# A graph network on one core: preparation rearranged, row numbers computed inside the first layer, sums and norms of the last convolution in place and norms later on ScalarE

## What was changed

In the preparation, two one-hot loops of VectorE read lane numbers in float16 instead of float32. For 36 of the 50 groups of four chunks, ScalarE now builds the one-hot matrices of keys (`same_h`) as relu(1 - |lane - key|) from the moment the keys are known, and TensorE uses 28 groups of these between the steps of the first one-hot loop; VectorE builds the last 14. In the second one-hot loop ScalarE builds one of the two lane matrices for 132 of the 200 chunks, as relu(weight - weight * |lane - destination|). A running sum made of nine shifted additions becomes one scan instruction; it and its store are placed ahead of the block of small start values. The window bits and the lane weights are computed earlier. The computation of the row numbers (`row_of`) after the running sum leaves the preparation: it is spread over steps 3 to 16 of layer 0 on VectorE and stored at step 25; gathers of layer 0 wait for `prep` instead of `row_of_made`.

In layer 4 and the final stage, `mid` and `x_in` become two buffers of the same use: the inputs are loaded into the buffer, the sum is written over them, and the norm reads it there, so that two groups of each kind can be under way. In layer 4, ScalarE's `norm_f` and `norm_p` move from ahead of the messages and the plain group's activation to behind them, and VectorE's `low_p` moves ahead of `conv_p`. `split_weights` of layers 0 to 2 moves from step 10 to step 40.

```diff
+SAME_ACT, SAME_EVERY = 36, 7
+SAME_EARLY = CHUNKS // SAME_EVERY
+LANES_FIRST = 24
...
+def lanes_by_act(c):
+
+    return c >= LANES_FIRST and c % QUAD != QUAD - 1
...
+        def norm_rows(kind, i):
+
+            return (mid, x_in)[i % 2][:, kind, :, :]
...
             def load_x_f(k):
-                wait(sp, f_mid, k)
-                sp.dma_start(x_in[:, 0, :, :], group_rows(x_slots, k)).then_inc(x_f_loaded, 16)
+                if k >= 2:
+                    sp.wait_ge(f_out, fused(LAST, k - 2) + 1)
+                sp.dma_start(norm_rows(0, k), group_rows(x_slots, k)).then_inc(x_f_loaded[k % 2], 16)
 
             def load_x_p(j):
-                wait(sp, p_mid, j)
-                sp.dma_start(x_in[:, 1, :, :], group_rows(x_slots, group_of(j))).then_inc(x_p_loaded, 16)
+                if j >= 2:
+                    sp.wait_ge(p_out, unit(LAST, j - 2) + 1)
+                sp.dma_start(norm_rows(1, j), group_rows(x_slots, group_of(j))).then_inc(
+                    x_p_loaded[j % 2], 16)
...
+                    if s == 0 and k == FUSED // 2:
+                        sp.wait_ge(row_of_made, 1)
+                        sp.dma_start(row_of.rearrange("(p t) o -> p (t o)", t=TILES), rows_i).then_inc(row_of_stored, 16)
...
-            pool.wait_ge(row_of_made, 1)
+            pool.wait_ge(prep, 1)
...
+                if c % SAME_EVERY == SAME_EVERY - 1:
+                    taken_nodes(c // SAME_EVERY)
...
+            for k in range(SAME_EARLY, FUSED):
+                taken_nodes(k)
...
+            def lanes_off(k):
+                wait(act, same_hot, k - 1)
+                for c in range(QUAD):
+                    i = k * QUAD + c
+                    last = nc.scalar.activation(same_off[:, k % 2, c * P:(c + 1) * P], lane_f, ACT.Abs,
+                                                bias=neg_key[:, i:i + 1])
+                last.then_inc(same_far, 1)
+
+            def keep_same(k):
                 act.wait_ge(same_hot, k + 1)
                 nc.scalar.copy(same_all[:, k * QUAD:(k + 1) * QUAD, :].rearrange("p c j -> p (c j)"),
                                same_h[:, k % 2, :]).then_inc(same_kept, 1)
+
+            act.wait_ge(keys_made, 1)
+            lanes_off(0)
+            for k in range(SAME_ACT):
+                if k + 1 < SAME_ACT:
+                    lanes_off(k + 1)
+                act.wait_ge(same_far, k + 1)
+                wait(act, same_used, k - 1)
+                wait(act, same_kept, k - 1)
+                nc.scalar.activation(same_h[:, k % 2, :], same_off[:, k % 2, :], ACT.Relu, bias=ones[:, 0:1],
+                                     scale=-1.0).then_inc(same_hot, 1)
+                if k > 0:
+                    keep_same(k - 1)
+            for k in range(SAME_ACT - 1, FUSED):
+                keep_same(k)
+
+
+            act.wait_ge(lanes_known, 1)
+            by_act = [c for c in range(CHUNKS) if lanes_by_act(c)]
+
+            def lane_off_of(i):
+                c = by_act[i]
+                wait(act, lanes_made, i - QUAD + 1)
+                nc.scalar.activation(lane_off[:, i % QUAD, :], lane_f, ACT.Abs, bias=neg_lane[:, c:c + 1]).then_inc(
+                    lanes_far, 1)
+
+            lane_off_of(0)
+            for i, c in enumerate(by_act):
+                if i + 1 < len(by_act):
+                    lane_off_of(i + 1)
+                act.wait_ge(lanes_far, i + 1)
+                act.wait_ge(hot_used, CHUNKS + c - 3)
+                nc.scalar.activation(hot_lane[:, c % 4, 1, :], lane_off[:, i % QUAD, :], ACT.Relu,
+                                     bias=at_lane[:, c:c + 1], scale=neg_weight[:, c:c + 1]).then_inc(lanes_made, 1)
+            act.wait_ge(hot_used, 2 * CHUNKS)
+            act.wait_ge(lanes_known, 2)
+            nc.scalar.copy(tile_sum, ps_b[:, 1, 0:TILES]).then_inc(row_sums_kept, 1)
+            nc.scalar.copy(lane_sum, ps_d[:, 1, 0:TILES]).then_inc(row_sums_kept, 1)
...
-                    last = nc.scalar.activation(to[:, t, :], mid[:, kind, t, :], ACT.Identity,
+                    last = nc.scalar.activation(to[:, t, :], norm_rows(kind, i)[:, t, :], ACT.Identity,
                                                 bias=ln_bias[:, kind, t:t + 1], scale=ln_rstd[:, kind, t:t + 1])
...
                         if 0 < k < PLAIN:
                             dev_p(m - 1)
                     high_f(n)
-                    if s == LAST:
-                        if k > 1:
-                            norm_f(n - 2)
-                        if 0 < k < PLAIN:
-                            norm_p(m - 1)
...
                         high_p(m + 1)
                     if plain and s < LAST:
                         rows_p_out(m, ps_b)
+                    if s == LAST:
+                        if k > 1:
+                            norm_f(n - 2)
+                        if 0 < k < PLAIN:
+                            norm_p(m - 1)
                     activate_f(n)
...
             for c in range(CHUNKS):
                 wait(dve, hot_used, c - 3)
                 V.tensor_scalar(hot_tile[:, c % 4, :], tile_h, free_t[:, c:c + 1], None, ALU.is_equal)
-                V.tensor_scalar(hot_lane[:, c % 4, 0, :], lane_f, free_p[:, c:c + 1], None,
+                V.tensor_scalar(hot_lane[:, c % 4, 0, :], lane_h, free_p[:, c:c + 1], None,
                                 ALU.is_equal).then_inc(hot_made, 1)
+
+            def sums_up_to(of):
+
+                v(V.tensor_tensor_scan(running, all_ones, of, 0.0, ALU.mult, ALU.add))
+
+            v(V.memset(all_ones, 1.0))
+            v(V.memset(wide[4][:, 0:P], 0.0))
+            dve.wait_ge(hot_used, CHUNKS)
+            sums_up_to(ps_a[:, 0, 0:TILES])
+            v(V.tensor_copy(totals, running[:, TILES - 1:TILES]), totals_made)
+            dve.wait_ge(offsets_made, 1)
+            v(V.tensor_copy(offset, ps_a[:, 1, 0:1]))
+            v(V.scalar_tensor_tensor(out=wide[0], in0=running, scalar=offset, in1=node_no, op0=ALU.add,
+                                     op1=ALU.add), free_made)
 
 
             v(V.tensor_tensor(starts[:, 0:2], first_slot[:, 0:2], upto_col, ALU.subtract))
...
-            def run_up(base):
-
-                a, b = running
-                for i in range(9):
-                    by = 1 << i
-                    v(V.tensor_tensor(b[:, base:], a[:, base:], a[:, base - by:base + TILES - by], ALU.add))
...
+            for i in range(6, -1, -1):
+                by = float(1 << i)
...
-            for k in range(FUSED):
-                wait(dve, same_used, k - 1)
-                wait(dve, same_kept, k - 1)
+            for k in range(SAME_ACT, FUSED):
+                dve.wait_ge(same_used, k - 1)
+                dve.wait_ge(same_kept, k - 1)
                 for c in range(QUAD):
                     i = k * QUAD + c
-                    last = V.tensor_scalar(same_h[:, k % 2, c * P:(c + 1) * P], lane_f, key_c[:, i:i + 1], None,
+                    last = V.tensor_scalar(same_h[:, k % 2, c * P:(c + 1) * P], lane_h, key_c[:, i:i + 1], None,
                                            ALU.is_equal)
                 last.then_inc(same_hot, 1)
 
...
             for c in range(CHUNKS):
                 wait(dve, hot_used, CHUNKS + c - 3)
                 V.tensor_scalar(hot_tile[:, c % 4, :], tile_h, dst_t[:, c:c + 1], None, ALU.is_equal)
-                V.tensor_scalar(hot_lane[:, c % 4, 0, :], lane_f, dst_p[:, c:c + 1], at_tile[:, c:c + 1],
-                                ALU.is_equal, ALU.mult)
-                V.tensor_scalar(hot_lane[:, c % 4, 1, :], lane_f, dst_p[:, c:c + 1], at_lane[:, c:c + 1],
-                                ALU.is_equal, ALU.mult).then_inc(hot_made, 1)
+                last = V.tensor_scalar(hot_lane[:, c % 4, 0, :], lane_h, dst_p[:, c:c + 1], at_tile[:, c:c + 1],
+                                       ALU.is_equal, ALU.mult)
+                if not lanes_by_act(c):
+                    last = V.tensor_scalar(hot_lane[:, c % 4, 1, :], lane_h, dst_p[:, c:c + 1], at_lane[:, c:c + 1],
+                                           ALU.is_equal, ALU.mult)
+                last.then_inc(hot_made, 1)
...
+            dve.wait_ge(lanes_made, sum(lanes_by_act(c) for c in range(CHUNKS)))
+            V.memset(tmp[:, :], 0.0).then_inc(lanes_known, 1)
+            dve.wait_ge(row_sums_kept, 1)
+            v(V.tensor_scalar(is_dst, tile_sum, 0.0, None, ALU.is_gt))
             dve.wait_ge(starts_summed, 1)
-            v(V.tensor_tensor(running[0][:, base:], ps_c[:, 1, 0:TILES], is_dst, ALU.subtract))
-            sums = run_up(base)
-            v(V.tensor_copy(totals, sums[:, base + TILES - 1:base + TILES]), totals_made)
+            v(V.tensor_tensor(row_at, ps_c[:, 1, 0:TILES], is_dst, ALU.subtract))
+            sums_up_to(row_at)
+            v(V.tensor_copy(totals, running[:, TILES - 1:TILES]), totals_made)
             dve.wait_ge(offsets_made, 2)
             v(V.tensor_copy(offset, ps_a[:, 1, 1:2]))
```

(158 more changed lines are left out.)

48 lines of the change are left out of this document (13 added, 35 removed).

## The program it belongs to

```python
def conv(x, e, src, dst, W, b):
    m = relu(x[src] + e)
    return relu((x + segment_sum(m, dst, N)) @ W + b)

x0 = x
for i in range(4):
    x = conv(x, e, src, dst, W_conv[i], b_conv[i])
    e = relu(e @ W_edge[i] + b_edge[i])
    x = batch_norm(x, gamma[i], beta[i])
x = conv(x, e, src, dst, W_conv[3], b_conv[3]) + x0
x = layernorm(x0 + x)
x = layernorm(x + relu(x @ W + segment_sum((x @ M)[src], dst, N)))
```

## Where the time went without the edit

| what | before |
|---|---|
| time, median of 3 (lowest to highest) | 5157.1 us (5149.41 to 5158.82) |
| the profiled execution: its own time, its span | 5155.71 us, 5154.0 us |
| TensorE matmul busy | 4495.5 us (87%) |
| VectorE busy | 3906.7 us (76%) |
| ScalarE busy | 3116.1 us (60%) |
| GpSimd busy | 2243.1 us (44%) |
| DMA moved | 1129.13 MB, 219 GB/s |
| granted TensorE clock, mean | 0.957 |

### Its profile

The page is one execution under the profiler, slowest core; times in us unless marked ns, Lnnn a source line. Parts: engine busy times, 40 slices in busy tenths (PEclk is TensorE's granted clock), DMA queues, the critical chain, the costliest instruction groups (busy, mean ns, idle before and its releaser), DMA issues.

```text
span 5154.0 us, 81419 instructions
## 1 busy us (share of the span) xinstructions
PE 4495.5 (87%) x27711; PEld 3848.6 (75%) x27711; DVE 3906.7 (76%) x8457; ACT 3116.1 (60%) x5092; POOL 2243.1 (44%) x2231
## 2 busy tenths in 40 slices
PE   5366999998999998999999999987777776998987
PEld 2115888887888887888887888876666665888876
DVE  8996767666888887888878888868877875555554
ACT  0204667665777775777766777756666664445454
POOL 0205777775555542222213222213222221677776
PEclk9698999999999999999999999999998998999999
DMA  0105888885777766777767777766766664455553
GB/s 23 50 1 195 302 301 305 306 304 206 256 258 257 255 237 213 255 256 257 256 210 237 256 256 256 258 216 228 247 238 241 246 242 164 158 173 173 174 168 131
DMA packets 360064, 1129.13 MB, mean 219 GB/s; under 512 B 65713, under 2 KB 92050, under 8 KB 359394
## 3 DMA queue, kind: packets, MB, share of 16 engines
q1 hardware_dynamic: 257154, 862.14, 47.3%
q0 software_dynamic: 102496, 261.75, 16.5%
HBM read 655.05 MB, written 468.60 MB: 218 GB/s over the span
## 4 chain that ended last, share of the span: by engine, by line
PE 47%; POOL 20%; DVE 13%; issue 11%; ACT 7%; DMA 2%; SPq 0%; DVEq 0%; POOLq 0%; ACTq 0%
PE ps_c L383 8%; PE ps_c L385 8%; PE ps_c L384 8%; POOL got L652 7%; POOL out_nodes L712 7%; PE ps_a L827 6%; PE ps_b L857 6%; PE ps_d L834 5%; POOL rows_p L652 3%; POOL rows_f L652 3%; PE ps_b L834 3%; ACT res_p L1216 2%; ACT res_f L1216 1%; DVE zp_low L1777 1%; DVE mid L1851 1%
## 5 line engine op out<-in xcount | busy, mean ns | idle before, releaser
L652 POOL DMA_INDIRECT got<-nodes,src_row x1000 | 1042.7, 1043 | 2140.0 <-PE ps_b L857 1569.7
L857 PE MATMUL ps_b<-same,got 128*128 128x128 f32 x4800 | 593.3, 277 | 35.5 <-DMA got<-nodes,src_row 16.6
L857 PEld LDWEIGHTS ps_b<-same,got 128*128 128x128 f32 x4800 | 565.2, 193 | 41.4 <-issue 28.0
L1171 ACT ACTIVATE out_f<-ps_c,bias 128x512 f32<-128x512 f32 x500 | 343.6, 689 | 387.3 <-PE ps_c L385 387.1
L383 PE MATMUL ps_c<-zf_high,wc_high 128*128 128x512 f32 x1000 | 436.1, 436 | 6.6 <-DVE zf_low L1770 6.6
L1128 ACT CAST zf_high<-z_f 128x512 fp32r<-128x512 f32 x500 | 299.3, 622 | 214.1 <-DVE z_f L1755 212.0
L383 PE MATMUL ps_c<-zp_high,wc_high 128*128 128x512 f32 x980 | 412.0, 420 | 18.3 <-DVE zp_low L1810 14.9
L1784 DVE BATCH_NORM_STATS2 stats<-out_f 128x6 f32<-128x504 f32 x400 | 273.3, 685 | 189.0 <-ACT out_f L1171 188.9
L384 PE MATMUL ps_c<-zf_low,wc_high 128*128 128x512 f32 x1000 | 413.1, 413 | 0.0
L385 PE MATMUL ps_c<-zf_high,wc_low 128*128 128x512 f32 x1000 | 412.3, 412 | 0.0
L834 PE MATMUL ps_b<-ident,out_p 128*128 128x128 f32 x1920 | 260.1, 280 | 169.1 <-ACT out_p L1162 169.1
(11 more groups left out here) (343 smaller groups left out, 11673.5 us busy)
## 6 DMA issues: line engine op xcount, KB each, us to landing
nodes<-res_f SPq DMA_DIRECT2D x250, 512.0 KB
rows_f<-nodes SPq DMA_DIRECT2D x250, 512.0 KB, 5.4
nodes<-res_p SPq DMA_DIRECT2D x245, 512.0 KB, 2.7
rows_p<-nodes SPq DMA_DIRECT2D x245, 512.0 KB
edge_t<-e_out SPq DMA_DIRECT2D x200, 512.0 KB, 3.3
ein<-edge_t SPq DMA_DIRECT2D x200, 512.0 KB, 5.4
x_in<-x_slots SPq DMA_DIRECT2D x99, 512.0 KB, 4.4
ein<-in_edge SPq DMA_DIRECT2D x50, 512.0 KB, 7.5
```

The costliest lines, as they stand in the source:

```text
L652: nc.gpsimd.indirect_dma_start(out=to, out_offset=None, in_=table, in_offset=bass.IndirectOffsetOnAxis(ap=index, axis=0)).then_inc(done, 16)
L857: last = nc.tensor.matmul(ps_b[:, h, c * P:(c + 1) * P], got[:, n % 3, c, h * P:(h + 1) * P], same[:, c, :], start=True, stop=True)
L1171: nc.scalar.activation(out_f[:, ho, :], ps_c[:, ho, :], ACT.Relu, bias=bias[:, ho:ho + 1]).then_inc(f_active, 1)
```

## Measured

Run time went down by 4.8%.

| | before | after |
|---|---|---|
| time, median | 5156.3 us (5149.4 to 5158.8) | 4908.9 us (4908.5 to 4910.0) |
| ratio, 95% interval | | 0.9523 [0.9506, 0.9539] |
| profiled span | 5154.0 us | 4908.2 us |
| GpSimd's first gather of layer 0 | at 413.96 us | at 317.31 us |
| granted TensorE clock, mean | 0.957 | 0.972 |

The change takes 247 us (4.8%) off the time. Cut at the same events in both traces (first gather of layer 0; first and last square root of the batch norms; first sum of the final stage), the spans differ by 245.8 us: preparation 96.7 less, layer 0 1.4 less, layers 1 to 3 0.2 more, layer 4 150.7 less, final stage 2.7 more.

The account below looks back on a forecast made before the run. The prediction took VectorE to bound the preparation and a chain of waits through ScalarE's norms to bound layer 4. Its terms, 115 - 10 + 125 = 230 us less, gave 4927 us, range 4865 to 4995.

Parts of the forecast that it names:

- 115 us less in the preparation: Preparation, ahead of layer 0: shorter VectorE chain, after some loss in waits between three engines, saves 115 us.
- 10 more in layer 0: Layer 0: moved row numbers cost VectorE about 25 us; it has room, but bursts hold its chain, so 10 us added.
- 125 less in layer 4: Layer 4: ScalarE's normed rows leave the chain of waits, saving 2.5 us in each of 50 steps, 125 us.
- steps of 14.7 us: Layer 4: steps fall from 17.2 to 14.7 us, with VectorE, about 14 us of work a step, as next limit.
- The chain that the prediction followed: Layer 4: chain of waits of a 17.2 us step, with normed rows of 1.97 us plain and about as much fused.
- about 40 were said: Second one-hot loop of the preparation: about 40 us less, leaving an estimated 105 to 115 us.
- the row numbers 25 (25): Preparation, behind the second one-hot loop: about 25 of the 40 us of row numbers leave the chain.
- the limit of that loop: Second one-hot loop: ScalarE's two instructions per chunk become the new limit, at an estimated 105 to 115 us.
- 20 us for float16 lanes in the first loop: First one-hot loop of the preparation: float16 takes an estimated 20 us from VectorE's chain.
- the key matrices: Preparation: most of VectorE's 41.1 us of key matrices leave its chain, about 10 us stay.
- The final stage stays, as said: Final stage: its 794 us, with GpSimd issuing 596 instructions, stay unchanged.
- The counter-case: Late norms stretch layer 4 steps to 19 us, hand-overs leave 55 us of preparation's gain: about 5200 us; slower: 0.04.

## Review

### Why the prediction was right, and where its sizes were off

The prediction was 4927 us, from 115 us less in the preparation, 10 more in layer 0 and 125 less in layer 4. Measured: 4908.9 us. The main cause is layer 4, which lost 150.7 us because three rings of waits of nearly equal length were cut together; the second is the preparation, 96.7 us. A ring is a chain of waits that leads through several engines back to the same instruction one step later. The total came nearer than its parts: 18 us too much in the preparation stood against 26 too little in layer 4 and 11 in layer 0, and that is luck.

**Layer 4: the direction was right, the reason only half.** The prediction said that ScalarE's normed rows lay in the chain of every step, that they leave it when they stand behind the activation, and that VectorE's own work, about 14 us, comes next, with steps of 14.7 us. Most steps did come to 13.9 us, with VectorE busy 486 of 500 us. But the norms' place alone does not do it. From 5061.4 us with the new preparation and the old layer 4, the later norms with the second buffer gave 10 us (5051.6), the subtraction for the next plain group moved ahead of the plain group's sum and statistics gave 38 (5023.6), and all together gave 152 (4908.9). The chain that the prediction followed, 17.2 us, held both the norms and that sum, so either move shortens it; two other rings stood just behind. One leads over ScalarE's norms and TensorE's fused product, 16.8 us, and remains when the norms stand early; one leads over VectorE's two sums with statistics and TensorE's whole step, 17.1 us, and remains when the subtraction stands late. The prediction followed one chain of the trace, gave the move of the subtraction no term and credited the norms' place with the gain of all; the sum held because the kernel has both moves.

**The second buffer is a condition, not a gain.** With both orders changed but one buffer the kernel took 5109.4 us, 48 more than with the old layer 4, since VectorE's sum then waits 4.3 us a step for a norm that comes later; with the norms early the second buffer changed nothing (5024.3 with it, 5023.6 without).

**The preparation: 115 us were said, 96.7 came.** The second one-hot loop gave 43 us (about 40 were said) and the row numbers 25 (25). But the limit of that loop was named wrongly, and its size was met by luck: ScalarE was not the limit, VectorE stayed busy 106.27 of 106.30 us. An estimate from the pace: 132 fewer matrices at 0.25 us are 33 us, and the other 10 come from the closer starts of the float16 instructions, which the prediction did not count there.

The terms that were mis-sized lie ahead of that loop, where about 28 us came. First, 20 us for float16 lanes in the first loop, read from 396 float16 columns taking hardly longer than 128 float32 ones (307 and 287 ns, in lines of other loops). After the change 396 float16 columns take 315 ns there and 128 take 244, so about 210 ns of either do not depend on the columns (an estimate from these two), and the change of type does not touch them: the starts of successive chunks came 0.396 instead of 0.429 us apart, 6.6 us in all. Second, the key matrices: 31 us of VectorE's work did leave, but a new wait of 15.7 us took half its place. ScalarE paused 14.8 us because TensorE, which frees its two buffers, stood waiting for small matrices (the heads) that VectorE had yet to make. With TensorE's key groups moved ahead of the heads the pause was 1.1 us and the kernel took 4896.2 us.

The Trainium skill (VectorE: DVE Perf Modes, "The perf-mode tier table") has `tensor_scalar` in SBUF at 2 elements a cycle for fp32 and 4 for bf16, which at the page's 0.96 GHz makes 33 ns less for 128 columns, if float16 counts as bf16 does (an estimate from the page). By that rule the trace of the single comparison agrees, 277 to 244 ns; with the product, the starts came 29 ns closer (0.255 to 0.226 us), while the mean duration fell only from 329 to 325 ns.

**Layer 0: 10 us were added, none came.** About 22 us of VectorE's row numbers moved there, and the stage takes 809.0 instead of 810.3 us: GpSimd issues its 596 instructions in both, and the bursts fit into time that VectorE had (it works 567.3 of the 809.0 us, and 550.6 before). The 25 us that left the preparation are 23.5 us of these row numbers with their gaps and 4.4 us of additions that one scan replaces, less 2.7 us, because VectorE's splitting of weights now stands ahead of the first gather and stood behind it before.

**The final stage stays, as said.** VectorE's sums no longer wait there for ScalarE's rows, 185 us in the kernel before; instead VectorE's waits for ScalarE's deviations grew from 129 to 322 us, and the stage takes 772.3 instead of 769.6 us. GpSimd's gathers and scatters, about 12 a step at 1.28 us, set it: beside gaps of 0.3 us between them GpSimd is idle for only 27 us of the stage. It is busy 3.1 us more than before (567.1 against 564.0); why, no run shows.

**The counter-case did not happen.** It was that loads into the shared buffers, released only by a late norm, would hold each step; VectorE's waits in layer 4 add up to 5.5 of 500 us, none on a load.

### What to carry to other kernels

When engines run fixed programs and meet in semaphores, write down the ring of waits that remains after the edit, through every engine's own order, before crediting it with the chain that it cuts: here two rings of 16.8 and 17.1 us stood behind the chain of 17.2 that the trace showed, and one move alone gave 10 or 38 us of 152. An edit that delays a consumer needs the buffer that lets the producer go on, and work handed to an idle engine needs the engine that frees its buffers to get there in time. A shorter wait gains only on the engine that sets its stage: 185 us of waits taken from VectorE's sums in the final stage came back as 193 us more at another of its instructions.

### What the hardware showed that was not expected

TensorE's product ran slower behind a wait. With the norms early and all else as in the changed kernel, TensorE stood idle for 3.3 us ahead of a turn back and the fused product in the step that was read (3.4 on average over 30 steps), and the granted clock over the 5 us behind it was 0.66, between its two levels (1.2 and 2.4 GHz): matmuls of 512 columns followed each other at 427 ns, against 232 ahead of the idle time. In the changed kernel the granted clock over 500 us of layer 4 is 0.98 and they come at 229 ns. Over the whole of layer 4 the same 4097 matmuls keep TensorE busy 642.5 instead of 691.7 us, so the shorter step also has a faster product; how much of the 150.7 us that makes, no run separates.

The scan over 396 columns took 0.98 us, against 0.57 for one addition of that size; nine additions had taken 5.41. The Trainium skill (DVE: opcode table, instruction layouts, handler registers and perf-mode slots, "Datapath and trigger behaviour") says that the scan runs at half throughput; by that rule, the trace agrees, since beyond about 0.16 us that the smallest instructions take, 0.82 is twice 0.41.
